# Chunk tables from small on-chip products, nodes a hundred to a partition, and layer two's tables made at the end of layer one

### Which function is being tuned?

```python
h = jnp.maximum(_layernorm(x, axis=-1), 0.0)
# layer one
msgs = h[src]
summed = jax.ops.segment_sum(msgs, dst, num_segments=n)
cnt = jax.ops.segment_sum(jnp.ones_like(dst, dtype=x.dtype), dst, num_segments=n)
neigh_mean = summed / jnp.maximum(cnt, 1.0)[:, None]
x = x + jax.nn.relu(jnp.concatenate([h, neigh_mean], axis=1) @ W + b)
# layer two
h = jnp.maximum(_layernorm(x, axis=-1), 0.0)
r = jax.nn.silu(jax.nn.silu(edge_attr_8 @ W1 + b1) @ W2 + b2) @ W3 + b3   # 4 blocks of 8x8 per edge
# m0, m1: products of h[src] and edge_attr_4 with those blocks
agg = jax.ops.segment_sum(messages, dst, num_segments=n_atoms) / np.sqrt(16.0)
x = x + h_self + agg
```

### What was edited?

- Nodes are numbered 100 to a partition (node = 100 times the partition plus a column), so that source key and column come from one division in place of two. The products that read or write `agg` by node now step over 100 columns in place of 25.
- The dense edges are loaded with one chunk to a partition (99 partitions of 2,688 edges) and decoded there; TensorE transposes them in 2 times 21 pieces.
- The lowest destinations and spans are spread over all partitions by products with the identity (`row_of`), in PSUM, not by way of HBM.
- ScalarE, not VectorE, takes layer one's own products out of PSUM; the bias comes in by a product with a row of ones.
- Layer two's chunk tables move from the start to the last steps of layer one: 1.65 MB of `dst` are loaded in step 100 of 104 and reduced after step 102. The weights of layer two are put in order there too.

```diff
-TB = -(-TILES // P)
-TREST = TILES - (TB - 1) * P
-TURNS = -(-TB // 4)
+DENSE = T * P
+FIT = 512 // ND
+TURNS = -(-T // FIT)
+LO_BANKS = (5, 0, 1, 2, 3)
...
-NP = 125
-
...
+        dst_two = pool_flat[:, 0:2 * CHUNK].bitcast(i32).rearrange("p (q e) -> p q e", q=2)
+        dst_rest = pool_flat[:, 2 * CHUNK:3 * CHUNK].bitcast(i32)
+        STAGE = 4 * DENSE
+        assert STAGE + CHUNK0 <= M_ALL
...
-            return t.rearrange("(q p j) f -> p q j f", q=QB, j=NQ)
+            return t.rearrange("(p q j) f -> p q j f", q=QB, j=NQ)
 
         def nodes_of(j):
 
-            first = (j // NQ) * QN + j % NQ
-            return slice(first, first + NQ * (NP - 1) + 1, NQ)
+            return slice(j, j + NJ * (NP - 1) + 1, NJ)
+
+        def quarter_of(q):
+
+            return agg1[:, 0:N].rearrange("f (p q j) -> f q p j", q=QB, j=NQ)[:, q]
+
+        def as_quarter(t):
+
+            return t.rearrange("f (p j) -> f p j", j=NQ)
 
         @block.sync
         def _(sp):
...
+            for b, js in enumerate(NORM_BLOCKS[0]):
+                sp.dma_start(x_sb[0:NP, js], x.rearrange("(p j) f -> p j f", j=NJ)[:, js]).then_inc(x_in[b], 16)
+            sp.dma_start(stage(0).bitcast(i32), dst[0:E0].rearrange("(p e) -> p e", e=DENSE)).then_inc(dst_dense_in, 16)
+            sp.dma_start(stage(1).bitcast(i32), src[0:E0].rearrange("(p e) -> p e", e=DENSE)).then_inc(src_dense_in, 16)
             sp.wait_ge(zeroed, 1)
             for q in range(QB):
-                sp.dma_start(w_self0[q * F:q * F + F, q * F:q * F + F], w0[0:F]).then_inc(weights_in, 16)
+                sp.dma_start(w_self0[q * F:q * F + F, q * F:q * F + F], w0[0:F]).then_inc(self_in, 16)
+                sp.dma_start(bias4[:, q * F:q * F + F], b0.unsqueeze(0)).then_inc(self_in, 16)
...
-            sp.wait_ge(spans, 12)
-            sp.dma_start(low_dram.rearrange("(q p) -> p q", q=4), low[:]).then_inc(spans_out, 16)
-            sp.dma_start(span_dram.rearrange("(q p) -> p q", q=5), span[:]).then_inc(spans_out, 16)
-            sp.dma_start(tile_dram.rearrange("(b p) -> p b", p=P), tile_low[:]).then_inc(spans_out, 16)
-            sp.wait_ge(spans_out, 48)
-            sp.dma_start(base0[:], low_dram[0:S].unsqueeze(0).broadcast_to([P, S])).then_inc(spans_in, 16)
-            sp.dma_start(own_base, low_dram[3 * P:3 * P + I0].unsqueeze(0).broadcast_to([P, I0])).then_inc(spans_in, 16)
-            sp.dma_start(chunk_span[:], span_dram[0:4 * P].unsqueeze(0).broadcast_to([P, 4 * P])).then_inc(spans_in, 16)
-            sp.dma_start(span_row[:, 0:P], span_dram[4 * P:5 * P].unsqueeze(0).broadcast_to([P, P])).then_inc(spans_in, 16)
-            by_chunk = tile_dram[0:TILES].rearrange("(s t) -> t s", t=T)
-            for t in range(T):
-                sp.dma_start(place[t * D:t * D + D], by_chunk[t:t + 1].broadcast_to([D, ND])).then_inc(spans_in, 16)
-            sp.wait_ge(decoded, 7)
-            sp.dma_start(lows, tile_dram[0:TILES].unsqueeze(0).broadcast_to([P, TILES])).then_inc(lows_in, 16)
-            write_h(0)
             sp.wait_ge(tables, 1)
...
+                if is_step(s, ND + 1):
+                    full = 2 * P
+                    sp.wait_ge(dense, (r + 1) * ND + 2)
+                    sp.sem_inc(L0.tick)
+                    sp.dma_start(dst_two, dst[0:full * CHUNK].rearrange("(q p e) -> p q e", q=2, e=CHUNK)).then_inc(dst_in, 16)
+                    sp.dma_start(dst_rest[0:S - 1 - full], dst[full * CHUNK:(S - 1) * CHUNK].rearrange("(p e) -> p e", e=CHUNK)).then_inc(dst_in, 16)
+                    sp.dma_start(dst_rest[S - 1 - full:S - full], dst[E - CHUNK:E].rearrange("(p e) -> p e", e=CHUNK)).then_inc(dst_in, 16)
...
+            act.dma_start(k_sb[:], consts[:, 0:K_SB]).then_inc(k_in, 16)
+            act.dma_start(dst_own[0:I0 - 1], dst[E0:E0 + (I0 - 1) * CHUNK0].rearrange("(p e) -> p e", e=CHUNK0)).then_inc(own_in, 16)
+            act.dma_start(dst_own[I0 - 1:I0], dst[E - CHUNK0:E].rearrange("(p e) -> p e", e=CHUNK0)).then_inc(own_in, 16)
+            act.dma_start(iota_raw, consts[:, K_SB:]).then_inc(iota_in, 16)
...
+            def keep_own(q):
+                act.wait_ge(self_ready, q + 1)
+                nc.scalar.activation(lin_sb[0:NP, q * QB:q * QB + QB], ps[0:NP, 2 + q % 2, 0:P].rearrange("p (j f) -> p j f", f=F),
+                                     ACT.Copy).then_inc(self_used, 1)
...
+                    if k == 0 and q >= 1:
+                        keep_own(q - 1)
+                if k == 0:
+                    keep_own(NQ - 1)
...
+            for b in range(2):
+                dve.wait_ge(x_in[b], 16)
+                centre(0, b)
...
+            dve.wait_ge(dst_dense_in, 16)
+            nc.vector.tensor_reduce(tile_low[0:ND], staged(0).bitcast(i32), AX.X, ALU.min).then_inc(spans, 1)
+            nc.vector.tensor_reduce(tile_span[0:ND], staged(0).bitcast(i32), AX.X, ALU.max).then_inc(spans, 1)
...
+            nc.vector.tensor_tensor(tile_rel[0:ND], tile_low[0:ND].unsqueeze(2).broadcast_to([ND, T, D]),
+                                    low[0:ND, 4:5].unsqueeze(2).broadcast_to([ND, T, D]), ALU.subtract).then_inc(spans, 1)
...
+            def take_tables():
+                dve.wait_ge(rowed, 1)
+                nc.vector.tensor_reduce(widest[:, 0:3], ps[:, 5, 0:3 * P].rearrange("p (q e) -> p q e", q=3), AX.X, ALU.max).then_inc(prep, 1)
+                nc.vector.tensor_copy(own_base, ps[:, 4, 0:I0]).then_inc(prep, 1)
+                nc.vector.tensor_copy(base_at[:, 0:I0], ps[0:1, 4, 0:I0]).then_inc(prep, 1)
+                nc.vector.tensor_copy(dense_base[:], ps[:, 4, P:P + ND]).then_inc(prep, 1)
+                nc.vector.tensor_copy(dense_at[:], ps[0:1, 4, P:P + ND]).then_inc(prep, 1)
+                dve.wait_ge(k_in, 16)
+                nc.vector.tensor_scalar(place[0:TD], ps[0:TD, 4, 2 * P:2 * P + ND], k_sb[0:TD, K_D:K_D + 1], None, ALU.add).then_inc(prep, 1)
...
+            floor_of(lo, code, (D - 1) / 2, D, 1)
+            nc.vector.scalar_tensor_tensor(out=code, in0=lo, scalar=float(KEYS - D), in1=code, op0=ALU.mult, op1=ALU.add).then_inc(decoded, 1)
             dve.wait_ge(decoded, 4)
-
-            floor_of(part, src_flat, (QN - 1) / 2, QN, 4)
-            nc.vector.scalar_tensor_tensor(out=stage(0), in0=part, scalar=-float(QN), in1=src_flat, op0=ALU.mult, op1=ALU.add).then_inc(decoded, 1)
+            take_tables()
+            dve.wait_ge(src_dense_in, 16)
+            floor_of(lo, src_int, (HI - 1) / 2, HI, 4)
+            nc.vector.scalar_tensor_tensor(out=stage(0), in0=lo, scalar=-float(HI), in1=src_int, op0=ALU.mult, op1=ALU.add).then_inc(decoded, 1)
...
-            floor_of(lo, stage(0), (NQ - 1) / 2, NQ, 7)
-            nc.vector.tensor_tensor(part, part, lo, ALU.subtract).then_inc(decoded, 1)
-            dve.wait_ge(decoded, 10)
-            nc.vector.scalar_tensor_tensor(out=part, in0=part, scalar=float(NQ), in1=stage(0), op0=ALU.mult, op1=ALU.add).then_inc(decoded, 1)
-            dve.wait_ge(decoded, 11)
-            nc.vector.scalar_tensor_tensor(out=code, in0=part, scalar=float(D), in1=code, op0=ALU.mult, op1=ALU.add).then_inc(decoded, 1)
+            nc.vector.scalar_tensor_tensor(out=code, in0=stage(0), scalar=float(D), in1=code, op0=ALU.mult, op1=ALU.add).then_inc(decoded, 1)
...
-            dve.wait_ge(b3_in, 32)
-            own_part(0)
-
             dve.wait_ge(split, 1)
             dve.wait_ge(h_out, 16 * QB)
+            dve.wait_ge(turned, NQ)
...
+            def reach_chunks(r):
+                last = slice(0, S - 2 * P)
+                dve.wait_ge(dst_in, (r + 1) * 48)
+                dve.wait_ge(rowed, r + 1)
+                nc.vector.tensor_reduce(low[:, 0:2], dst_two, AX.X, ALU.min).then_inc(reached, 1)
+                nc.vector.tensor_reduce(span[:, 0:2], dst_two, AX.X, ALU.max).then_inc(reached, 1)
+                nc.vector.tensor_reduce(low[last, 2:3], dst_rest[last].unsqueeze(1), AX.X, ALU.min).then_inc(reached, 1)
+                nc.vector.tensor_reduce(span[last, 2:3], dst_rest[last].unsqueeze(1), AX.X, ALU.max).then_inc(reached, 1)
+                dve.wait_ge(reached, r * 5 + 4)
...
                         one_hot(L0, r, n, s, onehot0, dst_sb[:, slot, 0:C0], MASKED0 if last else 0)
+                if is_step(s, ND + 3):
+                    reach_chunks(r)
...
+            def take_chunks():
+                dve.wait_ge(rowed, passes0 + 1)
+                nc.vector.tensor_copy(base0[:], ps[:, 6, 0:S]).then_inc(ready1, 1)
+                nc.vector.tensor_copy(base[:], ps[:, 6, 0:S]).then_inc(ready1, 1)
+                nc.vector.tensor_copy(base_at[:], ps[0:1, 6, 0:S]).then_inc(ready1, 1)
+                nc.vector.tensor_reduce(widest[:, 7:8], ps[:, 7, 0:3 * P].unsqueeze(1), AX.X, ALU.max).then_inc(ready1, 1)
...
+            def ready_weights():
+                dve.wait_ge(weights_in, 16 * NW)
+                nc.vector.tensor_scalar(w_self1[:], w_self1[:], MUL ** -0.5, None, ALU.mult).then_inc(ready1, 1)
...
```

(98 more changed lines are left out.)

232 lines of the change are left out of this document (85 added, 147 removed).

### Where does the old version spend its time?

The page is one execution under the profiler, slowest core; times in us unless marked ns, Lnnn a source line. Parts: engine busy times, 40 slices in busy tenths (PEclk is TensorE's granted clock), DMA queues, the critical chain, the costliest instruction groups (busy, mean ns, idle before and its releaser), DMA issues.

```text
span 5904.1 us, 135401 instructions
## 1 busy us (share of the span) xinstructions
PE 4808.0 (81%) x38742; PEld 3058.2 (52%) x38742; DVE 4287.2 (73%) x10857; ACT 3407.0 (58%) x10769; POOL 4337.9 (73%) x4403
## 2 busy tenths in 40 slices
PE   0888888888858888888888888888888888888887
PEld 0676676677654444444444444444444444444444
DVE  4888888888836777777767777777777777777776
ACT  0788888888815555555555555555555555555554
POOL 1777777777747777777777777777777777777775
PEclk9999999999959999998989988998998999899998
DMA  3000000000011111111111111111111111111111
GB/s 69 12 13 13 13 13 13 13 13 13 13 20 19 18 19 19 18 19 19 18 19 19 19 19 19 19 18 19 19 18 19 19 18 19 19 19 18 19 19 24
DMA packets 525313, 109.97 MB, mean 19 GB/s; under 512 B 450464, under 2 KB 521369, under 8 KB 525150
## 3 DMA queue, kind: packets, MB, share of 16 engines
q0 software_dynamic: 140288, 71.94, 8.3%
q1 hardware_dynamic: 384348, 37.45, 5.1%
q10 hardware_dynamic: 642, 0.17, 0.0%
HBM read 104.35 MB, written 4.81 MB: 18 GB/s over the span
## 4 chain that ended last, share of the span: by engine, by line
POOL 50%; issue 21%; PE 14%; DMA 5%; ACT 3%; DVE 3%; POOLq 1%; DVEq 0%; SPq 0%; ACTq 0%
POOL rows L514 50%; PE ps L1263 6%; DMA rows<-h_dram,src_sb 4%; PE ps L1249 2%; ACT shared L631 1%; PE ps L1224 1%; DVE both L1034 1%; DMA src_sb<-in_src 1%; PE ps L1232 1%; ACT shared L629 1%; PE ps L1204 1%; PE ps L1244 1%; PE ps L1272 1%; PE ps L1279 1%; POOLq L141 0%
## 5 line engine op out<-in xcount | busy, mean ns | idle before, releaser
L514 POOL DMA_INDIRECT rows<-h_dram,src_sb x4372 | 4307.8, 985 | 1470.3 <-issue 1448.4
L1263 PE MATMUL ps<-both,onehot 128*56 128x256 f32 x6456 | 1756.6, 420 | 0.0
L1027 DVE TENSOR_TENSOR both<-ps,shared 128x768 f32<-128x768 f32 x807 | 771.7, 956 | 849.1 <-PE ps L1249 788.7
L581 ACT ACTIVATE both<-ps 125x600 bf16<-125x600 f32 x2079 | 1228.8, 695 | 239.0 <-PE ps L1153 235.7
L1263 PEld LDWEIGHTS ps<-both,onehot 128*56 128x56 f32 x6456 | 842.1, 141 | 737.1 <-issue 299.9
L627 ACT ACTIVATE shared<-rows 128x32 f32<-128x32 f32 x807 | 187.2, 232 | 1655.3 <-DMA rows<-h_dram,src_sb 1650.9
L631 ACT ACTIVATE shared<-rows,sh_sb 128x24 f32<-128x24 f32 x3228 | 1006.1, 312 | 0.0
L1153 PE MATMUL ps<-shared,act 128*128 128x300 bf16 x4158 | 877.6, 296 | 108.4 <-DVE shared L907 86.8
L629 ACT ACTIVATE shared<-rows,sh_sb 128x8 f32<-128x8 f32 x3228 | 921.1, 285 | 0.0
L1249 PE MATMUL ps<-w_sb,act 64*128 64x256 f32 x6456 | 831.9, 377 | 0.0
L907 DVE TENSOR_SCALAR shared<-both,code_now 128x600 bf16<-128x600 f16 x2079 | 822.5, 396 | 0.0
(11 more groups left out here) (157 smaller groups left out, 3567.0 us busy)
## 6 DMA issues: line engine op xcount, KB each, us to landing
rows<-h_dram,src_sb POOLq DMA_INDIRECT x4372, 2.4
rad_sb<-in_edge_attr SPq DMA_DIRECT2D x538, 24.0 KB
sh_sb<-in_edge_attr SPq DMA_DIRECT2D x269, 24.0 KB
src_sb<-in_src SPq DMA_DIRECT2D x269, 6.0 KB
dst_sb<-in_dst SPq DMA_DIRECT2D x269, 6.0 KB
h_dram<-h_sb SPq DMA_DIRECT2D x8, 390.6 KB
src_sb<-in_src SPq DMA_DIRECT2D x104, 5.5 KB
dst_sb<-in_dst SPq DMA_DIRECT2D x104, 5.5 KB
```

Source lines behind the costliest of these rows:

```text
L514: pool.indirect_dma_start(out=rows[:, slot, c, 0:F], out_offset=None, in_=h_dram[k], in_offset=bass.IndirectOffsetOnAxis(ap=src_sb[:, slot ...
L581: nc.scalar.activation(counts[0:LO, slot, 0:HI * TD].rearrange("p (b h e) -> p b h e", b=2, e=TD)[:, :, :, k * D:k * D + D], ps[0:LO, PS_C ...
L1027: nc.vector.tensor_tensor(prod[slot][:, ts, 4 * B:7 * B].rearrange("p t (g w u) -> p t g w u", g=3, w=MUL), weights_of(slot, g)[:, :, 0:3 ...
L1263: ins = nc.tensor.matmul(ps[0:W, PS_SUM, 0:4 * B], onehot[:, slot, c], features, start=(c == 0), stop=(c == C - 1))
```

### What were the times without the change?

| | before |
|---|---|
| median of three runs | 5915.7 us (5908.9 to 5918.83) |
| the profiled execution, its own time | 5905.9 us |
| its span in the profile | 5904.1 us |
| PE (TensorE) busy | 4808.0 us, 81% |
| PEld (its weight loads) busy | 3058.2 us, 52% |
| DVE (VectorE) busy | 4287.2 us, 73% |
| ACT (ScalarE) busy | 3407.0 us, 58% |
| POOL (GpSimd) busy | 4337.9 us, 73% |

### What was expected?

A serial start was taken to bound the kernel, with layer one a fixed train of 104 steps behind it. Sum: 5915.7 - 85 (earlier first counting product) + 5 (stalled gathers) = about 5836 us, range 5812 to 5864.

### What happened to the run time?

The kernel needs nearly the same time, 0.42% less.

The changed kernel takes 5893.32 us (median of five runs, 5880.54 to 5898.93), beside 5916.11 us for the kernel before on the same chip: a ratio of 0.9958, 95% interval 0.9941 to 0.9976. It is 23 us faster; 80 us had been forecast.

The account below looks back on a forecast made before the run.

Parts of the forecast that it names:

- layer two is the same work: Layer two: its work is unchanged, so the forecast sum gives it no term.
- the first counting product at about 88 us: Start of the kernel: first counting product at about 88 us in place of 172.90, 85 us earlier.
- the rest of the split of the node table: Start, behind the own products: those were to end near 70 us, where the remaining tail begins.
- some 22 us from about 46: Start, layer one's own products on ScalarE: some 22 us long from about 46 us, ending near 70.
- The 75 us for loading, from 83 GB/s: Start: loading 6.2 MB (x, dense edges, smaller pieces, h out and back) at about 83 GB/s needs about 75 us.
- the tail from the rest of the split to the first counting product: Start, after the own products: the old 21 us tail stands little shortened, from near 70 to about 88 us.
- 5 us lost to gathers at the end of layer one: Layer one's tail: the 1.65 MB load, about 20 us on the gathers' index queue, stalls gathers for 5 us.
- The reductions and the reading of the tables: Layer one's tail: about 10 us and about 5.5 us of work fit VectorE's idle 12.28 and 6.56 us.
- The rival on the clock: Layer two: clock left at 0.88 costs TensorE 119 us, ending near 5955 us; slower by over 0.2% given 0.04.
- The sum: Whole kernel: 5915.7 less 85 at the start plus 5 for stalled gathers, about 5836 us.

Follow-up runs that it names:

- second execution: The changed kernel run again, unchanged, for a second trace: 5875.23 us beside 5893.81 for the kernel before, ratio 0.9966.
- second pair of traces: Unchanged repeats of both kernels: the kernel before 5901.67 us beside 5902.13 (ratio 0.9999), the changed kernel 5875.23 us beside 5893.81 (ratio 0.9966).
- first pair: First traces of the kernel before and the changed kernel, from the main measurement: medians 5916.11 and 5893.32 us, ratio 0.9958.

### Why was the prediction wrong?

The forecast was 5836 us, 80 us faster; the kernel became 23 us faster (ratio 0.9958, 0.9941 to 0.9976). The direction was right. Two of its steps missed by much, layer two and the time of the first counting product, and two small terms, the end of layer one and the end of the kernel, missed by 5 to 8 us each.

**Main cause of the outcome: the shorter start brings 47 us, 49 by the time layer two begins, and layer two gives 22 to 36 of them back.** That layer took 4111.5 us (4094.9 in a second execution) where it had taken 4075.2 (4073.0). The loss comes from GpSimd's gathers, which lose time to an instruction of VectorE that the change made start at worse moments. With nothing but VectorE's loop of layer two put back at about its old place in the program, by 23 idle semaphore increments ahead of it, that layer took 4069.8 us, and the kernel was 39.8 us faster than the kernel before on the same chip (5855.76 us beside 5895.59), not 19 to 23.

**Step "layer two is the same work": wrong.** The work is the same and its timing is not. GpSimd's gathers set the pace of layer two, 0.94 us each and 0.30 us between. One that starts while VectorE's one-hot instruction runs (it builds a chunk's table of destinations, 0.86 us) ends 0.82 us after that instruction, so it is longer by nearly all that was left of it. These additions summed to 76.2 us before and 110.7 and 94.8 us after; with them taken off, layer two lasts 3999 to 4001 us in all ten traces. With the one-hot cut to 4 of 56 columns they fell to about 25 us in both kernels, and layer two took 4025.2 us before and 4026.5 after: with short one-hots the loss of the changed kernel is gone. It lost more because VectorE, between the last instruction of one turn of its loop and the first of the next, sat idle for 1.34 us where it had been 1.12 us, and more of its 269 one-hots then started just ahead of a gather: 140 and 112 began more than 0.85 us after the last gather had, against 96 and 95 before and 83 with the loop put back. The gap alone does not decide it: with the loop of the kernel before moved by 42 increments the gap was 1.22 us, 47 began that late, and layer two took 4070.8 us, no longer than before.

**What the Trainium skill says of it.** Its page "SBUF — State Buffer", section "SBUF: two separate sides", has a VectorE instruction with two SBUF inputs and a GpSimd instruction that reads SBUF contend for a shared port pair: the one that starts first holds it, and the other is blocked until it is done. The trace agrees for the gathers: their end follows the one-hot's end by 0.82 us, whenever they had begun. It does not for the one-hots: one that starts at 3007.00 us, inside a gather that runs from 3006.12 to 3007.07, takes its usual 0.86 us.

**Step "the first counting product at about 88 us": off by 38 us.** The mechanism was right: the waits for the round trip through HBM are gone. Two terms of the sum were too small. First, the rest of the split of the node table, which follows the own products of layer one, was put at 70 us and began at 99.62. Of these 29.6 us, 20.2 went when the bias product was left out. Each own product is a chain of transpose, copy, bias product, product and copy, 1.64 us, and 25 of them held TensorE from 60.8 to about 102 us, where I had given "some 22 us from about 46". Without the bias product the chain ran at about 0.5 us, and the split's rest began at 79.42, right behind VectorE's decode. The bias product itself is 0.72 us of the chain, an estimated 18 us for 25 of them; the rest of what the chain lost goes with a faster TensorE (a transpose took 0.27 us in place of 0.41), and no run separates the two.

The other 9.4 us remain without the bias product, where VectorE's work on the edges, which began late, sets the time. The loads that ScalarE issues are only a part of that: one of them took it 23.41 us to issue, and with them moved to SyncE the squares of the node normalisation began at 15.37 us in place of 36.77, but the counting only 3.8 us earlier, because VectorE then waited 11.66 us for one of the moved loads. The 75 us for loading, from 83 GB/s, did not bind and were too many: the DMA queues moved 109 GB/s in the first 48.20 us of the kernel before, and as much in the first 61 us of the changed one.

Second, the tail from the rest of the split to the first counting product was put at 18 us and took 26.6, where the kernel before took 20.9. The table copies out of PSUM now write with a stride: 1.87 us each on VectorE, 0.52 before, and 0.93 on ScalarE, 0.43 before. The Trainium skill, "SBUF — State Buffer", section "Door 1: The DMA port swizzle (why `[64,N]` ≈ `[32,N]`)", notes that each access to another 16-byte line of SBUF pays a penalty; the copies now write 2-byte and 4-byte elements 21 elements apart, and the trace agrees with 1.87 us beside 0.52.

**Step "5 us lost to gathers at the end of layer one": not spent.** From the first counting product to the first product of the means it took 1532.3 us, 2.5 us less than before; in the second pair of traces it took 0.5 us more. The reductions and the reading of the tables hid in VectorE's idle time as forecast: 12.28 us in a step fell to 3.72, and 6.56 ahead of the means to 1.09.

**Not in the sum: the end.** The three copies of a quarter of the sums read with a stride after the renumbering and took 10.26 us in place of 5.40. The tail behind the last scatter product grew by 5.8 us (5.1 in the second pair).

**The rival on the clock.** That layer two's clock would fall to 0.88 and cost 119 us did not happen. It was 0.89 in one execution, 36 us longer, and 0.92 in another, still 22 us longer than the kernel before at 0.93. Of five timed executions, the first of these among them, four had a mean clock of 0.907 to 0.913 and took 5892.7 to 5898.9 us, and the one at 0.932 took 5880.5. So some 15 us go with the clock, but whether it causes them, for instance by moving the one-hots against the gathers, stays open, and with it the 16.6 us between the two traces.

**The sum, redone** with the second pair of traces (first counting product at 176.0 and 126.6 us): -80 forecast, +35.6 at the start, -4.6 up to layer two, +22.0 in layer two, +5.1 at the end: -21.9 us, which is the difference of these two executions (5896.6 and 5874.6 us); the medians gave 18.6 to 23 us. The first pair gives -80, +38.3, -7.6, +36.3 and +5.8: -7.2 us, the difference of 5904.1 and 5896.9.

### What carries over to other kernels?

Where one engine issues short instructions back to back and sets the pace, look at what the other engines run at the moment each begins: here a loop that came back to its head 0.22 us later went with 22 to 36 us over 4 ms, and they came back with its place. A stretch that a diff does not touch is the same work, but an estimate of it needs an allowance for phase, or a measurement of the untouched stretch by itself. And a new layout has to be priced at every copy that now strides, and a product put into a chain of small steps is priced by what the chain then takes per step: leaving the bias product out took 20 us off the start.

### What did the runs show of the hardware that had not been expected?

- The time of VectorE's way back to the head of a loop depends on where the loop stands in its program: 1.12 us, 1.22 us (42 instructions later, in the kernel before) and 1.34 us (some 22 earlier, changed kernel), and 1.12 us again with 23 instructions put in. Between the two steps of one turn, where VectorE does not go back, the median is 0.81 us in all ten traces. The Trainium skill, "Advanced Engine Details and Errata", section "Sequencer Memory", lists instruction caches with lines of 256 bytes; whether such lines are the reason no run here shows, and which places are good stays open. The 22 to 36 us are shown to go with the place in the changed kernel; in the kernel before, the one other place that was tried lost nothing.
- A gather that meets a VectorE instruction with two SBUF operands ends 0.82 us after it. Beside one of 3.48 us that began 0.14 us ahead of it, it took 4.16 us and ended 0.82 us after it, in the start of the kernel before:

```profile
151.97 3.48 DVE L817 TENSOR_TENSOR h_sb<-h_sb,wide_sb 125x3200 f32<-125x3200 f32 x1
152.11 4.16 POOL L514 DMA_INDIRECT rows<-h_dram,src_sb  x1 [0.30 <-issue]
```

- DMA issues in front of its work kept ScalarE idle for 33.91 us, until 36.77 us; one of them alone took 23.41 us to issue, and with three of them moved to SyncE it computed from 15.37 us.
